# Second layer in fp32r, its bias in a free row of the first, and VectorE's new low parts placed in its turn

## The chip, the cores and the metric

One core of a Trainium2 chip runs the whole program. The metric is the device time of one execution in microseconds. Times in the trace are counted from the first instruction.

## What is computed

A recommendation model's tower over a batch of 2048 samples. The reference, cut to what matters:

```python
e = stack([tbl_t[ids[:, t]] for t in range(26)], axis=1)       # 26 rows of 128 per sample
combined = concatenate([dense[:, None, :], e], axis=1)          # 27 vectors
z = concatenate([dense, upper_triangle(combined @ combined.T)]) # 128 + 351
h = concatenate([z, dense], axis=1)                             # 607
h = maximum(h @ W_top1 + b_top1, 0.0)                           # 512
h = maximum(h @ W_top2 + b_top2, 0.0)                           # 256
y = h @ W_top3                                                  # 1
```

## The kernel before

The batch runs in eight turns of 256 samples (two halves `b` of 128). Ten of the 26 tables are held in SBUF: VectorE compares ids with row numbers to make a one-hot (`make_onehot`, L508, three buffers), TensorE multiplies it with the table (`look_up`, L314, 16 matmuls), and ScalarE moves the result (`move_lookup`). The other 16 tables are gathered from HBM by GpSimd's indirect DMAs (L302) and transposed on TensorE four at a time (`transpose`, L338, packs k = 0 to 3). For each half, `gram` (L365) forms the products of all pairs of vectors in two rounds r of 64 small matmuls each; ScalarE and VectorE move each round into `gsb` (L529, L654 on), two copies each, and nine DMAs (`spread`, L210, one for each triple of columns, `HEIGHT[t]` rows of 1536 bytes) bring the products into `terms`, where the contraction dimension is the partition. The heights add up to 128.

The MLP of turn m runs inside turn m + 1. Layer 1 is already done in three fp32r products: each fp32 operand is a high part (rounded to fp32r) plus a low part (what is left), and high by high, low by high and high by low are added (`layer1`, L376). ScalarE makes `terms_high` (L666), VectorE makes `terms_low` by subtraction (L554). `relu1` (L677) adds the bias `b1s`, clips and writes `h1` in fp32. `layer2` (L396) multiplies `h1` with `w2s` in plain fp32: four chunks k for each of two output chunks c, of which c = 0 comes in two pieces, FIRST and SECOND, between the transposes of the second half. `layer3` (L405) comes after the second half's Gram products. Two banks `psM` carry all of the MLP, so chunk c of layer 1 waits until chunk c - 2 has been moved.

The order on TensorE in a turn: seven lookups, transposes of half 0, the other three lookups, layer 1 chunk 0, Gram of half 0, layer 1 chunks 1 to 3, transposes 0 and 1 of half 1, layer 2 FIRST, transposes 2 and 3, the rest of layer 2, Gram of half 1, layer 3. In the last turn there is no next turn's one-hot; ScalarE runs `high_terms(7, 0)` ahead of `gram(7, 1)`, VectorE `low_terms(7, 0)` and `low_last` likewise, and both wait for the spread of half 0. After the loop the second half's spread goes out on three queues at once: SP has triples 4, 7 and 8, ScalarE 5 and 6, GpSimd 0 to 3. TensorE fills that time with 28 throwaway matmuls (L473), and then layers 1 to 3 of turn 7 follow one another.

In the prologue each table is split into high and low once. ScalarE copies the raw table to `psM` (L631) and VectorE subtracts from there (L545). Each engine works strictly through its own list, and so does each DMA queue.

Of the kernel before, what the change touches and what calls it, by code (L numbers as in the profile page):

```python
# [4 lines left out]
P = 128  # L5
D = 128
BATCH = 2048
TURNS = 8
SPAN = 2 * P
# [8 lines left out]
HOTS = 3  # L18
# [23 lines left out]
assert sum(HEIGHT) == P  # L42
# [17 lines left out]
def build(nc, dense_t, gather_ids, lookup_ids, gather_tables, lookup_tables, w_terms, b1, w2, b2, w3, out):  # L60
# [4 lines left out]
    with ExitStack() as ctx:  # L65
        def sbuf(name, shape, dtype=fp32, stack=ctx):
            return stack.enter_context(nc.sbuf_tensor(name, shape, dtype))
# [4 lines left out]
        def sem(name):  # L72
            return ctx.enter_context(nc.semaphore(name))
# [6 lines left out]
        h1 = sbuf("h1", [P, CHUNKS1, SPAN])  # L80
# [10 lines left out]
        y = sbuf("y", [1, SPAN])  # L91
        w2s = sbuf("w2s", [P, CHUNKS1, HIDDEN2])
        w3s = sbuf("w3s", [P, CHUNKS2])
        b1s = sbuf("b1s", [P, CHUNKS1])
# [7 lines left out]
        onehot = [sbuf(f"onehot{n}", [P, BLOCKS, SPAN], f32r) for n in range(HOTS)]  # L102
        row_number = sbuf("row_number", [P, BLOCKS])
# [36 lines left out]
        low_ready = sem("low_ready")  # L140
        mlp_ready = sem("mlp_ready")
# [53 lines left out]
        def _(sp):  # L195
# [14 lines left out]
            def spread(turn, b, triples=range(TRIPLES)):  # L210

                sp.wait_ge(scalar_gram, turn * 4 + 2 * b + 2)
# [23 lines left out]
            sp.dma_start(w2s[:, :, :], w2.rearrange("(k p) n -> p k n", p=P)).then_inc(constants_in, 16)  # L236
            sp.dma_start(w3s[:, :], w3).then_inc(constants_in, 16)
            sp.dma_start(b1s[:, :], b1).then_inc(constants_in, 16)
# [74 lines left out]
        def _(pe):  # L313
# [62 lines left out]
            def layer1(m, c):  # L376
                if c == 0:
                    pe.wait_ge(high_ready, m * 2 + 2)

                    pe.wait_ge(mlp_moved, m * STEPS)  # L380
                    pe.wait_ge(item_low, ITEMS)
                    pe.wait_ge(constants_in, 16 * 4)
# [12 lines left out]

            def layer2(m, c, chunks):  # L396

                pe.wait_ge(mlp_moved, m * STEPS + max(chunks[-1] + 1, CHUNKS1 - 1 + c))
                for k in chunks:
# [34 lines left out]
            pe.wait_ge(item_low, LOOKUPS)  # L434

# [71 lines left out]
        def _(dve):  # L507
# [21 lines left out]
            def gram(turn, b, first=False):  # L529
                if not first:  # L530

                    dve.wait_ge(spread_in[b], turn * SPREAD)
                for r in range(2):
                    dve.wait_ge(gram_ready, turn * 4 + 2 * b + r + 1)
                    for q in (2, 3):
                        last = move_gram(dve.tensor_copy, b, r, q)
                    last.then_inc(vector_gram, 1)
# [28 lines left out]
            low_table(0)  # L566
            make_onehot(1, 0)
            low_table(1)
            low_table(2)
            gram(0, 0, True)  # L570
# [4 lines left out]
            gram(0, 1, True)  # L575
            make_onehot(1, 2)

            def one_turn(turn, more):
                for u in range(HOTS, LOOKUPS - 1):
                    make_onehot(turn, u)  # L580
                low_terms(turn - 1, 0)
                low_terms(turn - 1, 1)
                make_onehot(turn, LOOKUPS - 1)
                if more:
                    for u in range(HOTS):
                        make_onehot(turn + 1, u)
                gram(turn, 0)
# [6 lines left out]
                gram(turn, 1)  # L594
# [5 lines left out]
            low_last(0, COLS)  # L600

        @block.scalar
        def _(act):
# [50 lines left out]
            def gram(turn, b, first=False):  # L654
                if not first:

                    act.wait_ge(spread_in[b], turn * SPREAD)
                for r in range(2):
                    act.wait_ge(gram_ready, turn * 4 + 2 * b + r + 1)
                    for q in (0, 1):  # L660
                        last = move_gram(lambda to, of: act.activation(to, of, ACT.Copy), b, r, q)  # L661
                    last.then_inc(scalar_gram, 1)
# [24 lines left out]
            def move_y(m):  # L687
                act.wait_ge(mlp_ready, m * STEPS + STEPS)

                act.wait_ge(y_stored, m * 16 + 16)  # L690
                act.activation(y[:, :], psM[0:1, 0, 0:SPAN], ACT.Copy).then_inc(mlp_moved, 1)

            def store_y(m):
                act.wait_ge(mlp_moved, m * STEPS + STEPS)
                act.dma_start(out[:, bass.ds(m * SPAN, SPAN)], y[:, :]).then_inc(y_stored, 16)
# [35 lines left out]
            act.wait_ge(constants_in, 16 * 4)  # L731
            gram(0, 0, True)
# [4 lines left out]
            gram(0, 1, True)  # L737
# [3 lines left out]
            def one_turn(turn, more):  # L741
# [20 lines left out]
                gram(turn, 0)  # L762
# [11 lines left out]
                gram(turn, 1)  # L774
# [74 lines left out]
```

## Time and profile before

| | |
|---|---|
| median of 3 runs | 366.17 us (365.9 to 367.5) |
| the profiled execution | 365.55 us, of which 363.7 us lie between first and last instruction |
| TensorE busy | 94% |
| VectorE, ScalarE, GpSimd busy | 69%, 54%, 70% |
| granted TensorE clock | 1.00 (2.4 GHz) throughout |

A matmul row gives the time from issue to its modelled end, so rows of a stream overlap: what one matmul costs is the distance from one start to the next. A group in the timeline has the start of its first and the end of its last instruction. In the chain of waits each piece has only the time that it adds.

### The profile page before, as it was taken

Reading aid. Unit: us, or ns where it says so; the run is one execution under the profiler, and the core shown is the slowest. Engines: PE = TensorE matmul, PEld = TensorE weight load, DVE = VectorE, ACT = ScalarE, POOL = GpSimd, SP = SyncE. Lnnn points to the kernel's source line nnn. Section 1 sums busy time; section 2 is a strip of 40 time slices with the busy share of each in tenths; the row PEclk is TensorE's granted clock in tenths of the full one; section 3 lists DMA queues with packets and bytes.
Section 4 is the critical chain, followed back from the end, with each engine's and each line's share of the span. In section 5 each row is a group of like instructions: output and inputs, shape, how many; then the busy total and the mean of one; then the engine's idle time right before and its main releaser. Section 6 shows DMA issues by size and latency. Waiting matters only on the chain.

```text
span 363.7 us, 10170 instructions
## 1 busy us (share of the span) xinstructions
PE 342.7 (94%) x4156; PEld 323.5 (89%) x4156; DVE 250.2 (69%) x188; ACT 194.8 (54%) x347; POOL 253.6 (70%) x272
## 2 busy tenths in 40 slices
PE   1987759999999999999999999999999999999997
PEld 0877649999999998999999998999999998999985
DVE  4779778978379673978379773979379673972320
ACT  2398856474445654475445654475445654464423
POOL 6777876877777777777777777777777777775020
DMA  7997323343232523433233523442332523221000
GB/s 225 387 369 217 99 58 91 78 121 85 75 104 86 151 60 100 100 108 94 76 99 85 151 60 101 100 115 87 80 93 87 151 57 103 72 65 45 21 22 0
DMA packets 23179, 38.89 MB, mean 107 GB/s; under 512 B 7156, under 2 KB 12156, under 8 KB 23164
## 3 DMA queue, kind: packets, MB, share of 16 engines
q1 hardware_dynamic: 14627, 21.67, 19.2%
q0 software_dynamic: 8320, 16.83, 17.3%
q10 hardware_dynamic: 217, 0.20, 0.4%
q8 instruction: 8, 0.13, 0.1%
q14 instruction: 7, 0.06, 0.1%
HBM read 35.52 MB, written 0.01 MB: 98 GB/s over the span
## 4 chain that ended last, share of the span: by engine, by line
PE 80%; DVE 6%; ACT 5%; DMA 5%; issue 3%; POOL 0%; SPq 0%; DVEq 0%; ACTq 0%; POOLq 0%
PE psT L334 18%; PE psT L335 17%; PE psT L371 8%; PE psG L371 8%; PE psM L400 8%; DMA ids<-lookup_ids 4%; PE psM L388 4%; PE psM L393 4%; PE psM L389 4%; PE psT L350 4%; PE psG L350 3%; DVE onehot L519 2%; PE psM L408 2%; DVE table_low L545 2%; ACT table_high L621 1%
## 5 line engine op out<-in xcount | busy, mean ns | idle before, releaser
L302 POOL DMA_INDIRECT rows<-tbl,idx x256 | 244.2, 954 | 79.1 <-issue 76.0
L519 DVE TENSOR_TENSOR onehot<-psI,row_number 128x2048 fp32r<-128x2048 f32 x79 | 176.3, 2282 | 31.5 <-ACT psI L613 20.4
L334 PE MATMUL psT<-onehot,table_high 128*128 128x256 f32 x608 | 149.8, 287 | 2.6 <-DVE onehot L519 2.3
L335 PE MATMUL psT<-onehot,table_low 128*128 128x256 f32 x608 | 146.9, 283 | 0.0
L334 PEld LDWEIGHTS psT<-onehot,table_high 128*128 128x128 f32 x608 | 116.2, 191 | 6.7 <-issue 3.5
L335 PEld LDWEIGHTS psT<-onehot,table_low 128*128 128x128 f32 x608 | 116.4, 191 | 0.0
L639 ACT ACTIVATE vecT<-psT 128x256 f32<-128x256 f32 x80 | 51.5, 644 | 60.0 <-PE psT L335 59.9
L497 DVE COPY gsb<-psT 27x432 f32<-27x432 f32 x32 | 19.4, 606 | 30.4 <-PE psT L371 26.0
L371 PEld LDWEIGHTS psT<-vecT 128*64 128x64 f32 x1024 | 31.2, 138 | 6.7 <-issue 4.8
L371 PE MATMUL psT<-vecT 128*64 128x54 f32 x1024 | 33.2, 223 | 3.1 <-ACT vecT L639 1.7
L371 PE MATMUL psG<-vecT 128*64 128x54 f32 x1024 | 33.1, 222 | 0.1
L613 ACT ACTIVATE psI<-ids 128x512 f32<-128x512 int32 x39 | 26.2, 673 | 12.7 <-DMA ids<-lookup_ids 8.9
L371 PEld LDWEIGHTS psG<-vecT 128*64 128x64 f32 x1024 | 31.5, 138 | 0.3 <-issue 0.2
L400 PE MATMUL psM<-h,w2s 128*128 128x256 f32 x128 | 30.1, 379 | 0.0
L388 PE MATMUL psM<-terms_high,w_high 128*128 128x256 f32 x112 | 28.7, 288 | 0.0
L661 ACT ACTIVATE gsb<-psT 27x432 f32<-27x432 f32 x32 | 16.6, 520 | 22.2 <-PE psT L371 20.4
L389 PE MATMUL psM<-terms_high,w_low 128*128 128x256 f32 x112 | 27.9, 282 | 0.0
L679 ACT ACTIVATE h<-psM,b1s 128x256 f32<-128x256 f32 x30 | 14.2, 472 | 22.6 <-PE psM L393 20.6
L400 PEld LDWEIGHTS psM<-h,w2s 128*128 128x128 f32 x128 | 23.2, 190 | 2.5
L331 PE MATMUL psT<-onehot,raw_table 128*128 128x256 f32 x64 | 15.9, 411 | 8.6 <-DVE onehot L519 8.1
L497 DVE COPY gsb<-psG 27x432 f32<-27x432 f32 x32 | 19.4, 606 | 6.1 <-PE psG L371 5.6
L527 DVE COPY vecT<-psT 128x512 f32<-128x512 f32 x16 | 11.4, 714 | 17.5 <-PE psT L350 17.5
(68 smaller groups left out, 326.0 us busy)
## 6 DMA issues: line engine op xcount, KB each, us to landing
ids<-lookup_ids SPq DMA_DIRECT2D x39, 256.0 KB, 3.9
raw_table<-tbl SPq DMA_DIRECT2D x10, 512.0 KB, 10.5
rows<-tbl,idx POOLq DMA_INDIRECT x256
raw_w<-w_terms SPq DMA_DIRECT2D x5, 256.0 KB, 7.8
terms<-dense_t SPq DMA_DIRECT2D x8, 128.0 KB, 2.5
terms<-gsb SPq DMA_DIRECT2D x16, 39.0 KB
terms<-gsb SPq DMA_DIRECT2D x16, 36.0 KB
w2s<-w SPq DMA_DIRECT2D x1, 512.0 KB
```

The source lines that it names most:

```text
L302: pool.indirect_dma_start(out=rows[b][:, s, :], out_offset=None, in_=table, in_offset=bass.IndirectOffsetOnAxis(ap=idx[:, 2 * turn + b, s: ...
L334: pe.matmul(o, table_high[u][:, k, :], hot, start=k == 0, stop=False)
L335: last = pe.matmul(o, table_low[u][:, k, :], hot, start=False, stop=k == BLOCKS - 1)
L350: last = pe.transpose(pack_bank(b, k)[:, s * P:(s + 1) * P], rows[b][:, k * PACK + s, :], ident[:, :])
L371: last = pe.matmul(gram_banks(r)[64 * t:64 * t + 64, h, g * 2 * VECTORS:(g + 1) * 2 * VECTORS], vecT[:, at:at + 2, :].rearrange("d s v -> ...
L388: pe.matmul(o, w1_high[:, j, w], terms_high[:, :, j, :], start=j == 0, stop=False)
L389: pe.matmul(o, w1_low[:, j, w], terms_high[:, :, j, :], start=False, stop=False)
L400: last = pe.matmul(psM[:, c % 2, 0:SPAN], w2s[:, k, c * P:(c + 1) * P], h1[:, k, :], start=k == 0, stop=k == CHUNKS1 - 1)
L497: return move(gsb[ROWS * b:ROWS * b + VECTORS, :, at:at + PAIRS].rearrange("f v (h g) -> f v h g", h=2), gram_banks(r)[ROWS * q:ROWS * q + ...
L519: dve.tensor_tensor(onehot[u % HOTS][:, :, :], (psM[:, 0, 0:SPAN] if first and u == 0 else psI[n][:, u % 2, :]) .unsqueeze(1).to_broadcast ...
L613: act.activation(psI[q % 2][:, 0:n, :], ids[q % 2][:, 0:n, :], ACT.Copy).then_inc(ids_spread[q % 2], 1)
L639: act.activation(vecT[:, :, 1 + GATHERS + u], psT[:, u % 2, 0:SPAN], ACT.Copy)\
```

## The change

Layer 2 becomes three fp32r products as layer 1 is. ScalarE writes `h1_high`, a rounded ReLU without bias, and VectorE takes the low part with one instruction that reads the bank again: `max(bank, 0) - h1_high`. The bank is free, and `mlp_moved` counts, only after VectorE's instruction. The bias of layer 1 moves into a row of the weights whose partner in `terms` is 1.0: the heights of the triples now add up to 126, triple 5 has 17 rows for 18 and triple 7 has 23 for 24. W2 is split into high and low in the prologue. VectorE's list in a turn is rearranged. The output row `y` moves into a free partition of `gsb`, and GpSimd's descriptor scratch is halved to 4096 bytes.

```diff
-HEIGHT = [2, 5, 8, 11, 14, 18, 20, 24, 26]
+HEIGHT = [2, 5, 8, 11, 14, 17, 20, 23, 26]
+BIAS_ROW = sum(HEIGHT)
...
-                    last = pe.matmul(psM[:, c % 2, 0:SPAN], w2s[:, k, c * P:(c + 1) * P], h1[:, k, :],
-                                     start=k == 0, stop=k == CHUNKS1 - 1)
+                    pe.matmul(o, w2_high[:, k, w], h1_high[:, k, :], start=k == 0, stop=False)
+                    pe.matmul(o, w2_low[:, k, w], h1_high[:, k, :], start=False, stop=False)
+                    last = pe.matmul(o, w2_high[:, k, w], h1_low[:, k, :], start=False, stop=k == CHUNKS1 - 1)
...
+            def low_h1(m, c, bank=None):
+
+                dve.wait_ge(h1_high_ready, m * CHUNKS1 + c + 1)
+                dve.scalar_tensor_tensor(h1_low[:, c, :], psM[:, c % 2, 0:SPAN] if bank is None else bank, 0.0,
+                                         h1_high[:, c, :].bitcast(fp32), ALU.max, ALU.subtract).then_inc(mlp_moved, 1)
...
+            dve.memset(terms[P - 32:P, :, 0:COLS, :], 1.0).then_inc(bias_row_ready, 1)
...
             low_table(0)
+            dve.wait_ge(w2_high_ready, 1)
+            dve.tensor_tensor(w2_low[:, :, :], raw_w2[:, :, :], w2_high[:, :, :].bitcast(fp32), ALU.subtract)\
+               .then_inc(w2_low_ready, 1)
             make_onehot(1, 0)
...
                 if more:
-                    for u in range(HOTS):
-                        make_onehot(turn + 1, u)
-                gram(turn, 0)
+                    make_onehot(turn + 1, 0)
+                low_h1(turn - 1, 0)
+                if more:
+                    make_onehot(turn + 1, 1)
+                gram(turn, 0, 0)
+                low_h1(turn - 1, 1)
+                gram(turn, 0, 1)
+                low_h1(turn - 1, 2)
+                low_h1(turn - 1, 3)
                 for k in V_PACKS[1]:
                     pack(turn, 1, k)
+                if more:
+                    make_onehot(turn + 1, 2)
...
             low_last(0, COLS)
+            for c in range(CHUNKS1):
+                low_h1(TURNS - 1, c, last_bank(c))
...
-                act.activation(h1[:, c, :], psM[:, c % 2, 0:SPAN] if bank is None else bank, ACT.Relu, bias=b1s[:, c:c + 1])\
-                   .then_inc(mlp_moved, 1)
+                act.activation(h1_high[:, c, :], psM[:, c % 2, 0:SPAN] if bank is None else bank, ACT.Relu).then_inc(h1_high_ready, 1)
...
             high_item(RAW - 1)
+
+            act.wait_ge(w2_in, 16)
+            act.activation(w2_high[:, :, :], raw_w2[:, :, :], ACT.Copy).then_inc(w2_high_ready, 1)
```

## Rows read from the trace of the kernel before

**Rows 1.** The page: the span, and the DMA rate in 40 slices.

```profile
span 363.7 us, 10170 instructions
...
GB/s 225 387 369 217 99 58 91 78 121 85 75 104 86 151 60 100 100 108 94 76 99 85 151 60 101 100 115 87 80 93 87 151 57 103 72 65 45 21 22 0
```

**Rows 2.** Engines' busy time by stretch, one turn: start:end, length, busy and instructions, clock.

```profile
222.00:263.00 41.00, 41.00 (x524) 39.30 (x522) 29.70 (x23) 21.68 (x41) 30.95 (x33) 1.00 0.35 96
```

**Rows 3.** Timeline of TensorE in turn 3: start, length, engine, line, work.

```profile
131.11 0.28 PE L388 MATMUL psM<-terms_high,w_high 128*128 128x256 f32 x1
```

**Rows 4.** The chain that ended last, the same stretch: start, time added, work.

```profile
130.80 0.48 PE psM L393 x4
...
133.59 0.86 PE psM L400 x4
...
135.33 2.59 PE psM L400 x12
```

**Rows 5.** Timeline of TensorE where fp32 transposes are followed by an fp32r lookup.

```profile
115.27 1.03 PE L350 MATMUL psG<-ident,rows 128*128 128x128 f32 x8
...
116.26 0.28 PE L335 MATMUL psT<-onehot,table_low 128*128 128x256 f32 x1
```

**Rows 6.** Timeline of VectorE in turn 3, from the next turn's one-hots on.

```profile
123.55 6.69 DVE L519 TENSOR_TENSOR onehot<-psI,row_number 128x2048 fp32r<-128x2048 f32 x3 [2.92 <-ACT psI L613]
...
133.63 0.72 DVE L527 COPY vecT<-psT 128x512 f32<-128x512 f32 x1 [0.88 <-PE psT L350]
```

**Rows 7.** Timeline of ScalarE in turn 3: the ReLU of layer 1's chunk 1.

```profile
129.88 0.47 ACT L679 ACTIVATE h<-psM,b1s 128x256 f32<-128x256 f32 x1 [0.56 <-PE psM L393]
```

**Rows 8.** Instructions grouped by line and shape: count, busy us, mean ns of one.

```profile
L554 DVE TENSOR_TENSOR terms_low<-terms,terms_high 128x512 fp32r<-128x512 f32 x15 | 9.7, 682 | 2.9 <-ACT terms_high L666 2.9
```

**Rows 9.** Timelines of the prologue: ScalarE, VectorE and TensorE around the insertion.

```profile
39.54 2.06 ACT L621 ACTIVATE table_high<-raw_table 128x1024 fp32r<-128x1024 f32 x2
...
42.63 2.29 DVE L519 TENSOR_TENSOR onehot<-psI,row_number 128x2048 fp32r<-128x2048 f32 x1 [2.25 <-ACT psI L613]
...
49.85 1.06 PE L350 MATMUL psT<-ident,rows 128*128 128x128 f32 x8 [2.06 <-DVE gsb L497]
```

**Rows 10.** Timelines: VectorE's `table_low`, gathers beside it and beside `terms_low`, the last gather.

```profile
39.17 1.21 DVE L545 TENSOR_TENSOR table_low<-psM,table_high 128x1024 fp32r<-128x1024 f32 x1
...
39.49 0.94 POOL L302 DMA_INDIRECT rows<-tbl,idx  x1 [0.30 <-issue]
...
158.24 1.34 POOL L302 DMA_INDIRECT rows<-tbl,idx  x1 [0.30 <-issue]
...
332.48 0.94 POOL L302 DMA_INDIRECT rows<-tbl,idx  x1 [0.30 <-issue]
```

**Rows 11.** Timelines of the last turn: ScalarE, VectorE, TensorE and the SP queue.

```profile
333.01 1.22 DVE L497 COPY gsb<-psG 27x432 f32<-27x432 f32 x2 [0.57 <-PE psG L371]
...
334.31 0.67 SPq L190 DMA_DIRECT2D terms<-gsb  x1
...
334.62 0.47 ACT L679 ACTIVATE h<-psM,b1s 128x256 f32<-128x256 f32 x1 [0.56 <-PE psM L393]
...
339.04 1.04 PE L350 MATMUL psT<-ident,rows 128*128 128x128 f32 x8
...
343.08 0.62 ACT L666 ACTIVATE terms_high<-terms 128x512 fp32r<-128x512 f32 x1
...
346.59 1.23 DVE L497 COPY gsb<-psG 27x432 f32<-27x432 f32 x2 [0.57 <-PE psG L371]
```

**Rows 12.** DMA packets in two windows, one transfer each: 339.45:339.8 (18 rows), 341.8:342.2 (26).

```profile
DMA packets 27, 0.03 MB, mean 79 GB/s; under 512 B 9, under 2 KB 27, under 8 KB 27
...
DMA packets 39, 0.04 MB, mean 100 GB/s; under 512 B 13, under 2 KB 39, under 8 KB 39
...
q1 hardware_dynamic: 39, 0.04, 39.5%
```

**Rows 13.** The chain that ended last, between the last Gram product and the last layers.

```profile
350.03 1.92 DMA terms<-gsb
```

More of the change, by code:

```diff
@@ L36 @@
 PLACE_SAMPLE = [64 * (p // 64) + 32 * (p % 2) + p % 64 // 2 for p in range(P)]
-HEIGHT = [2, 5, 8, 11, 14, 18, 20, 24, 26]
+HEIGHT = [2, 5, 8, 11, 14, 17, 20, 23, 26]
 TRIPLES = len(HEIGHT)
 OFFSET = [sum(HEIGHT[:t]) for t in range(TRIPLES)]
-assert sum(HEIGHT) == P
+BIAS_ROW = sum(HEIGHT)
+assert BIAS_ROW < P
 COLS = 3
@@ L57, with build @@
 SPLIT_AT = [SPLIT_ORDER.index(n) for n in range(ITEMS)]
-def build(nc, dense_t, gather_ids, lookup_ids, gather_tables, lookup_tables, w_terms, b1, w2, b2, w3, out):
+def build(nc, dense_t, gather_ids, lookup_ids, gather_tables, lookup_tables, w_terms, w2, b2, w3, out):
     fp32, f32r, i32 = mybir.dt.float32, mybir.dt.float32r, mybir.dt.int32
@@ L79, in build @@
         w1_low = sbuf("w1_low", [P, TERMS, HIDDEN1], f32r)
-        h1 = sbuf("h1", [P, CHUNKS1, SPAN])
+        h1_high = sbuf("h1_high", [P, CHUNKS1, SPAN], f32r)
+        h1_low = sbuf("h1_low", [P, CHUNKS1, SPAN], f32r)
         terms_high = sbuf("terms_high", [P, 2, TERMS, P], f32r)
@@ L90, in build @@
         terms = sbuf("terms", [P, 2, TERMS, P])
-        y = sbuf("y", [1, SPAN])
-        w2s = sbuf("w2s", [P, CHUNKS1, HIDDEN2])
+        w2_high = sbuf("w2_high", [P, CHUNKS1, HIDDEN2], f32r)
+        with ExitStack() as early:
+            raw_w2 = sbuf("raw_w2", [P, CHUNKS1, HIDDEN2], stack=early)
+        w2_low = sbuf("w2_low", [P, CHUNKS1, HIDDEN2], f32r)
         w3s = sbuf("w3s", [P, CHUNKS2])
-        b1s = sbuf("b1s", [P, CHUNKS1])
         b2s = sbuf("b2s", [P, CHUNKS2])
@@ L140, in build @@
         low_ready = sem("low_ready")
+        bias_row_ready = sem("bias_row_ready")
+        w2_in = sem("w2_in")
+        w2_high_ready = sem("w2_high_ready")
+        w2_low_ready = sem("w2_low_ready")
+        h1_high_ready = sem("h1_high_ready")
         mlp_ready = sem("mlp_ready")
@@ L210, in spread @@
             def spread(turn, b, triples=range(TRIPLES)):
+                if turn == b == 0:
+                    sp.wait_ge(bias_row_ready, 1)
                 sp.wait_ge(scalar_gram, turn * 4 + 2 * b + 2)
@@ L527, in pack, with gram @@
                 dve.tensor_copy(*pack_places(b, k)).then_inc(vector_packs, 1)
-            def gram(turn, b, first=False):
-                if not first:
+            def gram(turn, b, r, first=False):
+                if r == 0 and not first:
                     dve.wait_ge(spread_in[b], turn * SPREAD)
[L533 to L537, printed above, removed]
+                dve.wait_ge(gram_ready, turn * 4 + 2 * b + r + 1)
+                for q in (2, 3):
+                    last = move_gram(dve.tensor_copy, b, r, q)
+                last.then_inc(vector_gram, 1)
             def low_table(n):
@@ L569, in _ @@
             low_table(2)
-            gram(0, 0, True)
+            for r in range(2):
+                gram(0, 0, r, True)
             low_table(3)
@@ L574, in _ @@
             make_onehot(1, 1)
-            gram(0, 1, True)
+            for r in range(2):
+                gram(0, 1, r, True)
             make_onehot(1, 2)
@@ L593, in one_turn @@
                     low_last(COLS, TERMS)
-                gram(turn, 1)
+                for r in range(2):
+                    gram(turn, 1, r)
             with dve.Fori(1, TURNS - 1) as turn:
@@ L652, in pack, with gram @@
                 act.activation(*pack_places(b, k), ACT.Copy).then_inc(scalar_packs, 1)
-            def gram(turn, b, first=False):
-                if not first:
+            def gram(turn, b, r, first=False):
+                if r == 0 and not first:
                     act.wait_ge(spread_in[b], turn * SPREAD)
[L658 to L662, printed above, removed]
+                act.wait_ge(gram_ready, turn * 4 + 2 * b + r + 1)
+                for q in (0, 1):
+                    last = move_gram(lambda to, of: act.activation(to, of, ACT.Copy), b, r, q)
+                last.then_inc(scalar_gram, 1)
             def high_terms(m, b):
@@ L690, in move_y @@
                 act.wait_ge(y_stored, m * 16 + 16)
-                act.activation(y[:, :], psM[0:1, 0, 0:SPAN], ACT.Copy).then_inc(mlp_moved, 1)
+                act.activation(y, psM[0:1, 0, 0:SPAN], ACT.Copy).then_inc(mlp_moved, 1)
             def store_y(m):
                 act.wait_ge(mlp_moved, m * STEPS + STEPS)
-                act.dma_start(out[:, bass.ds(m * SPAN, SPAN)], y[:, :]).then_inc(y_stored, 16)
+                act.dma_start(out[:, bass.ds(m * SPAN, SPAN)], y).then_inc(y_stored, 16)
             act.sem_inc(y_stored, 16)
@@ L730, in _ @@
             raw_to_bank(2)
-            act.wait_ge(constants_in, 16 * 4)
-            gram(0, 0, True)
+            act.wait_ge(constants_in, 16 * 2)
+            for r in range(2):
+                gram(0, 0, r, True)
             raw_to_bank(3)
@@ L736, in _ @@
             spread_ids(1, 2)
-            gram(0, 1, True)
+            for r in range(2):
+                gram(0, 1, r, True)
             for n in range(LOOKUPS, ITEMS):
@@ L761, in one_turn @@
                 relu1(turn - 1, 0)
-                gram(turn, 0)
+                for r in range(2):
+                    gram(turn, 0, r)
                 for c in range(1, CHUNKS1):
@@ L773, in one_turn @@
                     high_last_dense()
-                gram(turn, 1)
+                for r in range(2):
+                    gram(turn, 1, r)
                 move_y(turn - 1)
@@ L822 @@
             w_terms[OFFSET[t] + f, j] = w1[row_of_pair[u, v]]
+    w_terms[BIAS_ROW, 0] = inputs["b_top1"]
     w_terms[:, COLS] = w1[:D]
@@ L841 @@
           give("w_terms", w_terms),
-          give("b1", np.asarray(inputs["b_top1"]).reshape(CHUNKS1, P).T),
           give("w2", inputs["W_top2"]),
```

11 lines of the change are left out of this document (7 added, 4 removed).

## Prediction

> **What bounds the kernel now.** I read the page first, then busy time by turn, then the timelines of one middle turn, of the prologue and of the last turn. In a middle turn TensorE is busy for all of 41.00 us at full clock, VectorE for 29.70, GpSimd for 30.95 [rows 2]: what TensorE does not have to do there comes off the time, as long as nobody makes it wait. That holds for turns 1 to 7. It does not hold in the prologue, where TensorE waited 2.06 us for VectorE at 49.85 [rows 9], nor after TensorE's Gram products of turn 7, where the chain runs over VectorE's last move, the DMAs and the last layers [rows 11, 13]. The change takes work from TensorE and gives work to the two places where TensorE is not the bound, so the sum has two signs. It is made against the profiled execution (span 363.7 us [rows 1], 365.55 us in all, 0.62 us under the median of 366.17); the difference that comes out is added to the median.
>
> **Layer 2 on TensorE: -0.57 us a turn.** The reader is to see that the eight fp32 matmuls of a turn stand as 4 + 12 records and add 0.86 + 2.59 = 3.45 us to the chain [rows 4], 0.43 us a matmul. One fp32r matmul of the same 128x256 shape costs 0.12 us (four in 0.48 [rows 4]), so three products cost 0.36 and 24 of them 2.88 us. Changing from fp32 transposes to fp32r costs nothing extra: eight transposes take 0.88 us (135.33 less 133.59 + 0.86 [rows 4]), and the second lookup matmul behind such a group starts 0.99 us after the group began [rows 5], 0.88 + 0.12. Six full turns (1 to 6) give 6 x 0.57 = **-3.4 us**. Turn 7 is treated below.
>
> The Trainium skill (FP8 and Floating Point Precision, section TensorE Precision Notes) says that true fp32 takes four passes through the array. The trace disagrees in size: 0.43 us is 3.6 passes of 0.12. By four passes the gain would be 0.96 us a turn; I go by the rows.
>
> **Does TensorE wait for the low parts?** The longest new path is chunk 1 to chunk 3 of layer 1. `relu1` of chunk 1 runs from 129.88 for 0.47 us [rows 7] and TensorE starts chunk 3 at 131.11 [rows 3]. VectorE's `low_h1` stands between them now. No row shows this instruction; two-input VectorE instructions of 512 and 1024 columns take 0.682 and 1.21 us [rows 8, 10], which extended to 256 columns is 0.41. From above it is bounded by 0.72 us, a PSUM copy of twice the size [rows 6], from below by zero. With 0.41 and some 0.1 us of hand-over on each side it ends at 130.35 + 0.1 + 0.4 + 0.1 = 130.95: 0.15 us in time. VectorE itself is there early enough: two one-hots (6.69 / 3 = 2.23 us each, from 123.55 [rows 6]), `low_h1(0)` and one Gram move of 1.22 end at 129.7. The pack behind `low_h1(3)` starts about 0.1 us later than at 133.63 [rows 6]; it was done at 134.35 and transposes k = 3, which want it, came some 0.4 us after that (half of the 0.88 behind 134.45 [rows 4], less the pipeline's 0.15) and come 0.15 us earlier now. So each turn has two margins near zero. I take 0.05 us of stall a turn, **+0.3 us**, and keep 0 and 1.2 (0.2 a turn) as ends. Behind the waiting `low_h1(1)` on VectorE stands the move of Gram round 1; in a middle turn that move ends near 132.1, no later than now (one-hot 2 ended at 123.55 + 6.69 = 130.24 [rows 6], and two rounds of 1.22 came behind it), so the spread behind it on SP is not late. One-hot 2 moves behind the packs, about 136 to 138.2; the next turn's third lookup wants it: nothing.
>
> GpSimd keeps its pace of one gather per 0.94 + 0.30 us. The last one ends at 333.4 [rows 10] and is wanted by the transposes at 339.04 + 0.43 [rows 11]: 6 us, of which TensorE's gain takes 3.4. I allow 1.5 for landing, so about 1 us of cover stays; were it gone, each further 1 us costs 1 us. VectorE's two-input instruction from SBUF lengthens the gather beside it from 0.94 to 1.34 us; `low_h1` has one input in PSUM like L545, beside which a gather stays at 0.94 [rows 10]. Halving the descriptor scratch I cost at nothing, as never more than two gathers are in flight; the trace shows no price for less.
>
> **Prologue: +1.2 us.** ScalarE has no idle time around 41.6, where its two table splits (2.06 us, 1.03 each [rows 9]) end and the split of W2, of the same shape, is put in. VectorE's `low` of W2 waits for that and takes about 1.2 (L545's size [rows 10]): it ends at 41.6 + 1.0 + 0.1 + 1.15 = 43.85, where one-hot (1, 0) started at 42.63 before [rows 9]. Everything behind it is a chain of low tables, Gram moves and packs, to TensorE's wait at 49.85. Hence +1.2, ends 0.8 and 1.5. GpSimd's weight split follows by as much. The memset of the bias row lies in VectorE's idle time before the first one-hot; the waits for it and for W2 are met long before: nothing. One small DMA less on SP: nothing.
>
> **Turn 7 gives its gain back: +1.9 us.** With no next one-hots, VectorE moves Gram round 1 at 333.01 as soon as it is there, and SP's spread starts at 334.31 [rows 11]. Now `low_h1(1)` is ahead of that move, and it waits for a ReLU that ends at 334.62 + 0.47 = 335.09 [rows 11]: 335.2 + 0.4 + 1.25 = 336.85, so SP starts **2.6 us later**. The last of its nine transfers was over at 342.2 [rows 12], and ScalarE read it at 343.08 [rows 11], 0.9 us of slack. On ScalarE and VectorE `high_terms(7, 0)` and `low_terms(7, 0)` stand ahead of the moves of the last Gram products, so these wait now. To this comes the transfer shape.
>
> **The heights 17 and 23.** The reader is to see two packet counts: 18 rows went as 27 packets, 9 of them small, 26 rows as 39 with 13 small [rows 12]. One small packet closes each share, so 18 rows were on 9 engines and 26 on 13: the largest divisor up to 16. 17 and 23 have none but 1. I take it that all 17, and all 23, rows queue on a single engine.
>
> The Trainium skill says the same (DMA: Bandwidth & Descriptors, section Why a DMA increments its semaphore by 16 and not by 1): the number of engines is the largest one up to 16 that divides the slowest dimension, and 127 partitions all land on one. The trace agrees as far as it goes.
>
> A row of 1536 bytes keeps an engine busy for 0.395 x 0.4 x 16 / 26 = 0.097 us [rows 12]; at the fastest rate on the page, 387 GB/s over 16 engines [rows 1], it would be 0.064. I take 0.08, since both were measured on other patterns. Then in turn 7's first spread 17 rows take 1.4 and 23 rows 1.8 us; triple 7, issued 1.5 us after triple 5, ends with triple 8's share behind it 0.9 us later than now (0.4 to 1.3). ScalarE can read at 342.2 + 2.6 + 0.9 = 345.7; then `high_terms` 0.62, VectorE's two low parts 0.9 and two Gram rounds of 1.23: 345.7 + 0.65 + 0.9 + 2.5 = 349.7, where it ended at 346.59 + 1.23 = 347.82 [rows 11]. That is **+1.9** (1.4 to 2.7), and turn 7's own 0.57 us on TensorE vanishes in it. In middle turns ScalarE reads a spread only after seven lookups of 1.92 us (16 x 0.12), 13.4 us, and one lasts 342.2 - 334.3 = 7.9: covered.
>
> **Last spread: +1.1 us.** Triple 5 goes out on ScalarE's queue and triple 7 on SP's, and both stand on the same single engine if it is always the first: 17 + 2 + 23 + 2 + 1 = 45 rows from about 349.67 on. At 0.064, 0.08 and 0.097 us they end at 352.55, 353.3 and 354.0, where the spread was over at 350.03 + 1.92 = 351.95 [rows 13]. So +0.6, +1.3, +2.1; if the shares of two queues lie on two engines, +0.2. I take **+1.1**.
>
> **Last layers: -0.3 us.** Layer 2 saves 0.57, but must wait for `low_h1(2)` at its start, about 0.25. Ends -0.55 and +0.1.
>
> **Sum:** -3.4 + 0.3 + 1.2 + 1.9 + 1.1 - 0.3 = **+0.8 us**, 367.0 for the median. All low ends: -3.4 + 0 + 0.8 + 1.4 + 0.2 - 0.55 = -1.5; all high ends: -3.4 + 1.2 + 1.5 + 2.7 + 2.1 + 0.1 = +4.2.
>
> **The rivals.** (a) *The rows of 17 and 23 are spread like the others, or stacking them is free.* Then ScalarE reads at 344.8, VectorE ends at 348.8 (+1.0 for +1.9) and the last spread costs nothing: -3.4 + 0.3 + 1.2 + 1.0 - 0.3 = -1.2, **365.0**. For it: packets of one engine may overlap more than I think. Against: the packet counts. (b) *Slower: TensorE waits for VectorE in every turn.* If `low_h1` takes 0.7 us as the PSUM copy does, chunk 3 waits 0.2 and the pack behind two low parts another 0.2, 0.4 x 6 = 2.4 for 0.3, turn 7 another 0.3, the last layers 0.3: +3.5, **369.7**. It decides from about 0.55 us per `low_h1` on. Against: VectorE's rows scale with the columns. (c) *Stacked rows at 0.097 us or more*: turn 7 +2.7, last spread +2.1, in all +2.6 and up to +3.5, **369.2**. For it: the busy share of the packets; against: those packets disturb one another. (d) *The change does what it says and nothing else*: the whole of 8 x 0.57 comes off and prologue and last turn hide their additions: -4.6, **361.6**. For it: TensorE is busy everywhere in turns. Against: the rows of turn 7 have no cover for 2.6 us.
>
> **How the numbers follow.** The sum 0.58, its own range 365.3 to 368.6; (a) 0.13; (b) 0.10; (c) 0.16; (d) 0.03. The range of 8 in 10 goes from 364.2 to 369.8. 0.5%, about what a measurement can tell from no change, is 1.8 us: faster means below 364.3, slower above 368.0. Faster: (d) and a quarter of (a), with a little of the sum: 0.10. Slower: (b), (c) and a tenth of the sum: 0.32. Same: 0.58.
>
> **What the changed profile would show.** Right: about 40.4 us from one turn's first lookup to the next, layer 2 as 6 + 18 records of 0.12 us distance; one-hot (1, 0) at 43.85; `low_h1` rows of 0.4 us; in turn 7 SP's first spread DMA 2.6 us behind the second Gram round's old place, and ScalarE's L666 of that turn waiting for a DMA; transfers of 17 and 23 rows with a single small packet each, and a last spread that needs over 5 us from VectorE's last move. Wrong: turns still of 41 us with TensorE waiting for VectorE on L388 or L350 (rival b), 17 small packets for 17 rows (rival a), GpSimd's gathers over 1.25 us apart, or a granted clock under 1.00 near the end.

## The result, and the profile after

| | before | after |
|---|---|---|
| median, 20 runs each | 366.97 us (365.04 to 368.82) | 369.56 us (367.19 to 373.22) |
| profiled execution | 365.55 us, span 363.7 | 369.52 us, span 367.7 |
| its granted clock, mean | 1.00 | 0.986 |

The ratio is 1.0081, with a 95% interval of 1.0061 to 1.0101: **slower by 0.8%**. Here and below a ratio leaves out executions that lie over 1.5% above the fastest of the same kernel, and a median does not. The forecast was +0.8 us, or 0.2%, with "same" the likeliest outcome. The time lies inside the stated range, 0.24 us under its upper end, and outside the sum's own range of 365.3 to 368.6; that the change is slower was missed. The two spans differ by 4.0 us, the medians by 2.6: the profiled execution of before ran at full clock and lies 1.4 us under its median. Of 53 further runs of before, 23 kept a mean clock of 1.00; of the 26 of the changed kernel none did. At equal mean clock the changed kernel is still slower: 368.2 against 366.5 at 0.991, 370.6 against 368.1 at 0.986. So some 2 us remain that a lower mean clock does not explain.

The page of the changed kernel: its span and the two new kinds of instruction.

```profile
span 367.7 us, 10357 instructions
...
L576 DVE SCALAR_TENSOR_TENSOR h_low<-psM,h_high 128x256 fp32r<-128x256 f32 x30 | 12.7, 423 | 19.5 <-ACT h_high L718 19.3
L718 ACT ACTIVATE h_high<-psM 128x256 fp32r<-128x256 f32 x30 | 11.5, 384 | 25.1 <-PE psM L406 21.6
```

Busy time by stretch, the columns as in [rows 2]: two stretches of the prologue, one turn, one of the last layers.

```profile
45.54:48.95 3.41, 3.41 (x71) 3.41 (x69) 2.25 (x3) 1.99 (x3) 2.49 (x4) 0.50 0.25 66
55.78:59.19 3.41, 3.41 (x70) 3.41 (x68) 1.80 (x1) 0.60 (x1) 2.58 (x3) 0.50 0.31 84
184.06:224.38 40.32, 40.32 (x525) 39.24 (x524) 31.24 (x27) 21.15 (x41) 30.31 (x33) 1.00 0.35 97
356.15:359.56 3.41, 3.41 (x18) 3.41 (x17) 0.42 (x1) 0.74 (x2) 0.00 (x0) 0.50 0.00 0
```

A turn from first lookup to first lookup has 40.32 us, and TensorE is busy in all of it. In three other stretches the clock is at its lower level, 1.2 GHz.

Timeline of TensorE, changed kernel: prologue, start of turns 1 and 7, one layer 2, the end.

```profile
44.45 2.80 PE L384 MATMUL psT<-vecT 128*64 128x54 f32 x64 [2.63 <-ACT vecT L679]
...
50.59 1.06 PE L363 MATMUL psT<-ident,rows 128*128 128x128 f32 x8 [0.65 <-DVE gsb L514]
...
55.62 3.56 PE L384 MATMUL psT<-vecT 128*64 128x54 f32 x64 [0.96 <-DVE vecT L544]
...
61.03 0.39 PE L347 MATMUL psT<-onehot,table_high 128*128 128x256 f32 x1
...
172.84 0.28 PE L401 MATMUL psM<-terms_high,w_high 128*128 128x256 f32 x1
...
176.86 0.28 PE L416 MATMUL psM<-h_high,w_low 128*128 128x256 f32 x1
176.98 0.28 PE L417 MATMUL psM<-h_low,w_high 128*128 128x256 f32 x1
...
305.05 0.39 PE L347 MATMUL psT<-onehot,table_high 128*128 128x256 f32 x1
...
348.60 3.59 PE L490 MATMUL psT<-onehot,table_high 128*128 128x256 f32 x28 [0.17 <-DVE gsb L514]
355.48 0.39 PE L496 MATMUL psM<-terms_high,w_high 128*128 128x256 f32 x1 [3.29 <-ACT terms_high L714]
...
361.40 0.39 PE L415 MATMUL psM<-h_high,w_high 128*128 128x256 f32 x1
...
364.53 1.23 PE L424 MATMUL psM<-h,w3s 128*1 128x256 f32 x4
```

Rows of the same view of the kernel before that did not stand above, for the same points.

```profile
43.84 2.08 PE L371 MATMUL psT<-vecT 128*64 128x54 f32 x64 [1.71 <-ACT vecT L639]
...
54.56 2.08 PE L371 MATMUL psT<-vecT 128*64 128x54 f32 x64 [0.96 <-DVE vecT L527]
...
58.94 0.38 PE L334 MATMUL psT<-onehot,table_high 128*128 128x256 f32 x1
...
306.47 0.39 PE L334 MATMUL psT<-onehot,table_high 128*128 128x256 f32 x1
...
352.62 0.38 PE L479 MATMUL psM<-terms_high,w_high 128*128 128x256 f32 x1
...
357.02 3.62 PE L400 MATMUL psM<-h,w2s 128*128 128x256 f32 x16
360.57 1.23 PE L408 MATMUL psM<-h,w3s 128*1 128x256 f32 x4
```

VectorE of the changed kernel: prologue, turn 3, turn 7.

```profile
42.25 1.23 DVE L592 TENSOR_TENSOR w_low<-raw_w,w_high 128x1024 fp32r<-128x1024 f32 x1 [2.17 <-ACT w_high L764]
43.39 2.29 DVE L536 TENSOR_TENSOR onehot<-psI,row_number 128x2048 fp32r<-128x2048 f32 x1
...
172.02 0.42 DVE L576 SCALAR_TENSOR_TENSOR h_low<-psM,h_high 128x256 fp32r<-128x256 f32 x1 [0.49 <-ACT h_high L718]
...
334.09 1.22 DVE L514 COPY gsb<-psG 27x432 f32<-27x432 f32 x2
...
347.23 1.23 DVE L514 COPY gsb<-psG 27x432 f32<-27x432 f32 x2
```

ScalarE and SP of the changed kernel.

```profile
41.12 1.10 ACT L764 ACTIVATE w_high<-raw_w 128x1024 fp32r<-128x1024 f32 x1
42.06 0.66 ACT L679 ACTIVATE vecT<-psT 128x256 f32<-128x256 f32 x1
...
344.38 0.63 ACT L705 ACTIVATE terms_high<-terms 128x512 fp32r<-128x512 f32 x1 [3.21 <-DMA terms<-gsb]
...
354.91 0.52 ACT L714 ACTIVATE terms_high<-terms 128x384 fp32r<-128x384 f32 x1 [7.14 <-DMA terms<-gsb]
```

```profile
335.39 15.54 SPq L202 DMA_DIRECT2D terms<-gsb  x12
```

ScalarE of the kernel before, its read after the last spread.

```profile
352.04 0.52 ACT L675 ACTIVATE terms_high<-terms 128x384 fp32r<-128x384 f32 x1 [4.00 <-DMA terms<-gsb]
```

DMA packets over 353.5:354.95 in 40 slices of 0.036 us, and the q1 share over 352.5:353.9.

```profile
DMA  0101001101010000000000000000000000000000
...
q1 hardware_dynamic: 21, 0.03, 5.8%
```

DMA packets by queue at the start of the last spread, changed kernel (q1 is SP's queue, q10 ScalarE's, q0 GpSimd's): SP's over 349.8:350.86, then all that were sent over 350.86:351.32.

```profile
q1 hardware_dynamic: 26, 0.02, 8.7%
...
q10 hardware_dynamic: 29, 0.03, 23.5%
q0 software_dynamic: 30, 0.01, 9.9%
```

From these rows the 4.0 us close, cut at the places at which the prediction cut them:

| stretch | predicted | measured | from |
|---|---|---|---|
| to the first lookup of turn 1 | +1.2 | +2.1 | 61.03 - 58.94 |
| turns 1 to 6 | -3.4 + 0.3 | -3.5 | 305.05 - 61.03 against 306.47 - 58.94 |
| turn 7 to VectorE's last move | +1.9 | +2.1 | 348.46 - 305.05 against 347.82 - 306.47 |
| last spread, to ScalarE's read | +1.1 | +2.2 | 354.91 - 348.46 against 352.04 - 347.82 |
| last layers | -0.3 | +1.1 | 367.7 - 354.91 against 363.7 - 352.04 |

VectorE's last move ends at 347.23 + 1.23 = 348.46; ScalarE's read of before came at 352.04, where [rows 13] had landed. The rows that the prediction names turn 3 (123 to 136 us of the kernel before) belong to turn 2, counted as here with turn 7 the last; the rows of the changed kernel at 172 to 177 us are of turn 3. The order in a turn is the same, so the margins can be compared. Three terms missed: the spread, the prologue and the last layers.

### The profile page after: what moved, and what is told of

Read it like the earlier page. It is cut to its first block, busy times and chain, and to the rows that moved or that the text cites. A ratio compares the mean times of both kernels' runs of the same rounds, so it can differ in the third digit from the quotient of the medians.

```text
span 367.7 us, 10357 instructions
## 1 busy us (share of the span) xinstructions
PE 343.1 (93%) x4220; PEld 328.4 (89%) x4220; DVE 265.1 (72%) x222; ACT 192.5 (52%) x348; POOL 253.6 (69%) x272
## 4 chain that ended last, share of the span: by engine, by line
PE 78%; ACT 6%; DVE 6%; DMA 4%; issue 4%; SPq 2%; POOL 0%; DVEq 0%; ACTq 0%; POOLq 0%
PE psT L347 18%; PE psT L348 17%; PE psT L384 9%; PE psG L384 8%; PE psM L401 4%; PE psM L406 3%; PE psM L402 3%; PE psT L363 3%; PE psG L363 3%; DVE onehot L536 3%; DMA raw_table<-tbl 2%; DMA terms<-gsb 2%; PE psM L415 2%; PE psM L424 2%; PE psM L416 2%
## 5 line engine op out<-in xcount | busy, mean ns | idle before, releaser
L384 PE MATMUL psT<-vecT 128*64 128x54 f32 x1024 | 35.7, 231 | 3.9 <-ACT vecT L679 2.6
L384 PEld LDWEIGHTS psT<-vecT 128*64 128x64 f32 x1024 | 33.6, 145 | 6.3 <-issue 3.5
L384 PE MATMUL psG<-vecT 128*64 128x54 f32 x1024 | 33.9, 226 | 0.0
L384 PEld LDWEIGHTS psG<-vecT 128*64 128x64 f32 x1024 | 32.6, 142 | 0.0
L576 DVE SCALAR_TENSOR_TENSOR h_low<-psM,h_high 128x256 fp32r<-128x256 f32 x30 | 12.7, 423 | 19.5 <-ACT h_high L718 19.3
L718 ACT ACTIVATE h_high<-psM 128x256 fp32r<-128x256 f32 x30 | 11.5, 384 | 25.1 <-PE psM L406 21.6
L700 ACT ACTIVATE gsb<-psG 27x432 f32<-27x432 f32 x32 | 16.7, 522 | 12.2 <-PE psG L384 12.0
L344 PEld LDWEIGHTS psT<-onehot,raw_table 128*128 128x128 f32 x64 | 13.2, 209 | 10.6 <-issue 8.0
```

The source lines that it names most:

```text
L344: last = pe.matmul(o, raw_table[u][:, k, :], hot.bitcast(fp32), start=k == 0, stop=k == BLOCKS - 1)
L384: last = pe.matmul(gram_banks(r)[64 * t:64 * t + 64, h, g * 2 * VECTORS:(g + 1) * 2 * VECTORS], vecT[:, at:at + 2, :].rearrange("d s v -> ...
```

## The experiments

The theory after reading the two traces: 17 and 23 rows each go over one DMA engine and cost some 2 us in the last spread; the longer idle of TensorE then lets its clock fall; the prologue pays for W2; turn 7 pays for its order; the turns gain in full. The rivals: the gain of the turns is smaller than it looks and the spread's delay is the low parts' fault; or the clock alone made the difference.

**The heights alone, in the kernel before.**

```diff
-HEIGHT = [2, 5, 8, 11, 14, 18, 20, 24, 26]
+HEIGHT = [2, 5, 8, 11, 16, 17, 20, 23, 26]
```

> The kernel before with one edit: the heights are [2, 5, 8, 11, 16, 17, 20, 23, 26] (17 for 18, 23 for 24, 16 for 14 so that they still add up to 128). Theory (a transfer of 17 or 23 rows stands on one DMA engine, and TensorE's clock falls in the longer wait): the last spread takes about 6.4 us from VectorE's last move instead of 4.1, the clock is at half for one stretch of the last layers, +1 us more: 2.5 to 3.7 us slower than before, ratio 1.007 to 1.010. Rival (the low parts of layer 2 make the end late and the heights are harmless): within 0.2% of before.

Measured 369.23 us, ratio 1.0102 (1.0047 to 1.0158); at a mean clock of 1.00 367.48 (3 runs) against 365.36 (11 runs), +2.1 us. VectorE's timeline, then ScalarE's:

```profile
345.79 1.23 DVE L497 COPY gsb<-psG 27x432 f32<-27x432 f32 x2 [0.57 <-PE psG L371]
```

```profile
353.44 0.52 ACT L675 ACTIVATE terms_high<-terms 128x384 fp32r<-128x384 f32 x1 [6.20 <-DMA terms<-gsb]
```

From the last move to the read it is 353.44 - 347.02 = 6.4 us, where before had 4.2 and the changed kernel 6.45. Nothing of layer 2 was changed here, so the heights alone make this delay. (Triple 4 has 16 rows for 14 too, one row for each of two more engines.) Rival (a) falls. One part of the expectation missed: TensorE had idled 2.34 us before the last layers, its clock stayed up, and layer 1 took 4.4 us. The heights alone did not bring the half clock.

**The changed kernel with heights 18 and 24** (the bias of layer 1 is left out, since no row is free for it).

```diff
-HEIGHT = [2, 5, 8, 11, 14, 17, 20, 23, 26]
+HEIGHT = [2, 5, 8, 11, 14, 18, 20, 24, 26]
...
-BIAS_ROW = sum(HEIGHT)
...
-    w_terms[BIAS_ROW, 0] = inputs["b_top1"]
```

> The changed kernel with the old heights, 18 and 24, which leaves no row for the bias: layer 1's bias is left out. Theory: the last spread is back at about 4.1 us, TensorE's clock stays up in the last layers and the first spread of turn 7 is 0.7 us shorter: 3.5 to 4.5 us faster than the changed kernel, ratio to before 0.996 to 1.000. Rival (heights harmless): ratio to before stays near 1.008.

Measured 364.80, ratio 0.9963 (0.9933 to 0.9994). VectorE's timeline, and the end of the last spread in the chain of waits:

```profile
345.96 1.23 DVE L512 COPY gsb<-psG 27x432 f32<-27x432 f32 x2
```

```profile
351.45 0.53 ACT terms_high L712
```

VectorE's last move ended at 347.19, the read came 4.3 us later. TensorE had idled 1.11 us, its clock stayed up, and layer 1 took 4.4 us (352.02 to 356.46). With even transfers the change is a small gain, 0.4%, of which turn 7 and the prologue still take their part.

**Without W2's low part** (layer 2 uses the high part of W2 twice; ScalarE makes it later, between two raw tables).

```diff
-                    pe.matmul(o, w2_low[:, k, w], h1_high[:, k, :], start=False, stop=False)
+                    pe.matmul(o, w2_high[:, k, w], h1_high[:, k, :], start=False, stop=False)
...
-            act.wait_ge(w2_in, 16)
-            act.activation(w2_high[:, :, :], raw_w2[:, :, :], ACT.Copy).then_inc(w2_high_ready, 1)
...
             raw_to_bank(1)
+            act.wait_ge(w2_in, 16)
+            act.activation(w2_high[:, :, :], raw_w2[:, :, :], ACT.Copy).then_inc(w2_high_ready, 1)
             raw_to_bank(2)
...
-            dve.wait_ge(w2_high_ready, 1)
-            dve.tensor_tensor(w2_low[:, :, :], raw_w2[:, :, :], w2_high[:, :, :].bitcast(fp32), ALU.subtract)\
-               .then_inc(w2_low_ready, 1)
```

> The changed kernel without VectorE's split of W2: the low part of W2 is left out (its high part is used twice), and ScalarE makes the high part between its copies of raw tables 1 and 2, where it waited before. Theory (prologue: 1.2 us of work on the path, and about 0.9 us of half clock that the longer gaps bring): turn 1 starts at 59.0 instead of 61.0, 2 us faster than the changed kernel, ratio to before 1.002 to 1.004. Rival (the clock falls in the prologue for another reason, such as the work at its start): the half-clock stretches near 45 and 56 us stay, and only 1.2 us are gained, ratio 1.004 to 1.006.

Measured 368.19, ratio 1.0048 (1.0018 to 1.0077). Its interval takes in both expectations, so the median does not tell them apart; the trace does. Timeline of TensorE:

```profile
57.70 0.39 PE L347 MATMUL psT<-onehot,table_high 128*128 128x256 f32 x1
```

Turn 1 starts at 57.70, 3.3 us before the changed kernel's 61.03, with no stretch at 1.2 GHz in the prologue. Of these, 1.5 us are there at one-hot (1, 0), which starts at 41.91 for 43.39: VectorE's `low` of W2, and 0.4 from loads that came earlier in this execution (a table split at 38.47 for 38.86). Another 1.5 lie in the Gram products of half 1, 3.87 us at full clock for 5.41; the last 0.3 lie between transposes and products.

**The last turn in before's order** (Gram round 1 is moved ahead of `low_h1(1)` in turn 7 alone).

```diff
-                low_h1(turn - 1, 1)
+                if more:
+                    low_h1(turn - 1, 1)
                 gram(turn, 0, 1)
+                if not more:
+                    low_h1(turn - 1, 1)
```

> The changed kernel with one edit in the last turn alone: VectorE moves round 1 of half 0's Gram products ahead of the low part of layer 1's chunk 1. Theory: SP's first spread of turn 7 starts 2.5 us earlier, ScalarE no longer waits 3.2 us for it, VectorE's last move ends 2 us earlier: 367.5, ratio to before 1.002 to 1.004. Rival (that wait is hidden behind TensorE's own work): ratio stays near 1.008.

Measured 367.51, ratio 1.0004 (0.9970 to 1.0039); the interval takes in the expected 1.002 to 1.004. Timelines of SP and VectorE, and ScalarE's piece of the chain:

```profile
332.89 15.54 SPq L202 DMA_DIRECT2D terms<-gsb  x12
```

```profile
344.72 1.23 DVE L514 COPY gsb<-psG 27x432 f32<-27x432 f32 x2
```

```profile
352.31 0.53 ACT terms_high L717
```

SP starts 2.5 us earlier, VectorE's last move ends 2.5 us earlier (345.95). The spread is as slow as in the changed kernel (6.4 us). TensorE had idled 2.45 us instead of 3.29, its clock stayed up, and layer 1 took 4.4 us where the changed kernel took 5.9. So in this profile the order on VectorE went along with the clock as well; whether the median gained by it, the interval does not tell.

**More throwaway matmuls.** `WARM` from 28 to 56.

> The changed kernel with 56 throwaway matmuls instead of 28 ahead of the last layers, 3.4 us more of them, about as long as TensorE stood idle there. Theory (the last layers ran 1.5 us longer because TensorE stood idle for 3.4 us and its clock went to half): the last layer 1 takes 4.4 us again instead of 5.9; ratio to before falls from 1.008 to 1.003 or 1.005. Rival (the clock falls there whatever TensorE does before): ratio stays at 1.008, or rises if the matmuls end too late.

Measured 368.74, ratio 1.0081 (1.0051 to 1.0111); the changed kernel, run again beside it:

> The changed kernel itself, on the same chip as the three above. All theories: ratio to before 1.006 to 1.010, turns of 40.3 us.

370.03, ratio 1.0102 (1.0057 to 1.0147). The medians differ by 1.3 us, the intervals overlap. The expected ratio of 1.003 to 1.005 was missed: 1.0081 is what the rival said. The timeline of TensorE with 56:

```profile
348.75 6.95 PE L490 MATMUL psT<-onehot,table_high 128*128 128x256 f32 x56 [0.17 <-DVE gsb L514]
```

TensorE is busy up to the read, the clock stays at 1.00 there, and layer 1 takes 4.43 us, against 5.9 in the changed kernel and in its repetition. This one profile bears the mechanism out; its worth in the median is not shown. W2's `low` took 2.71 us in this execution instead of 1.23, with GpSimd's split of the weights and a gather beside it; the cause was not isolated.

**All three one-hots ahead of the low parts**, as before's list had them.

```diff
                 if more:
-                    make_onehot(turn + 1, 0)
+                    for u in range(HOTS):
+                        make_onehot(turn + 1, u)
                 low_h1(turn - 1, 0)
-                if more:
-                    make_onehot(turn + 1, 1)
...
-                if more:
-                    make_onehot(turn + 1, 2)
```

> The changed kernel with all three one-hots of the next turn ahead of the low parts, as they stood ahead of the Gram moves before; the Gram moves and low parts keep their order. Theory (the low part of chunk 0 frees the bank for chunk 2, so VectorE's order matters): the low part of chunk 0 ends near 130.7 in turn 3 and TensorE waits 1 to 1.5 us a turn, six turns: 6 to 8 us slower than the changed kernel, ratio to before 1.024 to 1.031. Rival (TensorE has enough other work between): no difference from the changed kernel.

Measured 377.27, ratio 1.0295 (1.0263 to 1.0328), as expected. The chain in turn 3:

```profile
174.48 2.20 DVE onehot L536
176.68 0.42 DVE h_low L576
...
177.15 0.39 PE psM L401
```

Now TensorE waits for `low_h1(0)`, which stands behind the third one-hot. This is what rival (b) feared, by another cause: turns 1 to 6 take 251.4 us (62.77 to 314.17), 7.4 more than the changed kernel's 244.0, or 1.2 a turn. The new order on VectorE is what the gain per turn hangs on.

**23 rows alone, in the kernel before.**

```diff
-HEIGHT = [2, 5, 8, 11, 14, 18, 20, 24, 26]
+HEIGHT = [2, 5, 8, 11, 14, 18, 20, 23, 27]
```

> The kernel before with one edit: triple 7 has 23 rows for 24 and triple 8 has 27 for 26 (27 has the divisor 9). So 18 rows are sent in shares as before and only 23 stand on one engine. Theory (the rows of both queues add up on the same engine, at 0.087 us a row as the trace of the changed kernel has it): 23 + 3 + 2 + 2 + 1 = 31 rows instead of 45, 1.2 us less than with both heights: from VectorE's last move to ScalarE's read 5.1 us, where it was 4.2 before and 6.4 with both; ratio 1.001 to 1.005. Rival (the two stacks run beside each other on different engines and 23 rows alone set the end): 6.3 us as with both, ratio as with both, 1.007 or more.

Measured 369.32, ratio 1.0098 (1.0067 to 1.0130). VectorE's timeline and the chain:

```profile
347.64 1.23 DVE L497 COPY gsb<-psG 27x432 f32<-27x432 f32 x2 [0.55 <-PE psG L371]
```

```profile
354.67 0.53 ACT terms_high L675
```

354.67 - 348.87 = 5.8 us, between the two expectations: the 23 rows make 1.6 of the 2.2 (triple 8, now 27 rows on 9 engines, was changed with them), and 17 rows beside them the rest. The packets were over 5.2 us behind the move (354.04), 0.3 sooner than with both heights, so the count of 31 rows for 45 was no guide. The ratio is the rival's, above the 1.001 to 1.005 of the theory: it stands for 3.3 us, twice what the spread explains. All four runs had a mean clock under 1.00, and in the profiled one a stretch at 1.2 GHz lies in the prologue, from 50.53, where nothing was changed.

**All remedies together**, which leave nothing out: 17, 20, 24 and 26 rows and the bias in row 127; ScalarE's queue takes triples 4 and 6; the last turn in before's order; W2's high part between the raw tables, its low part in VectorE's idle time of turn 1.

```diff
-HEIGHT = [2, 5, 8, 11, 14, 17, 20, 23, 26]
+HEIGHT = [2, 5, 8, 11, 14, 17, 20, 24, 26]
...
-        ACT_TRIPLES, POOL_TRIPLES = [5, 6], [0, 1, 2, 3]
+        ACT_TRIPLES, POOL_TRIPLES = [4, 6], [0, 1, 2, 3]
...
-            def one_turn(turn, more):
+            def one_turn(turn, more, split=False):
...
                 make_onehot(turn, LOOKUPS - 1)
+                if split:
+                    dve.wait_ge(w2_high_ready, 1)
+                    dve.tensor_tensor(w2_low[:, :, :], raw_w2[:, :, :], w2_high[:, :, :].bitcast(fp32), ALU.subtract)\
+                       .then_inc(w2_low_ready, 1)
...
-            with dve.Fori(1, TURNS - 1) as turn:
+            one_turn(1, True, True)
+            with dve.Fori(2, TURNS - 1) as turn:
...
```

> The changed kernel with four edits that leave nothing out: triple 7 has 24 rows again (the heights add up to 127 and the bias has row 127); in the last spread ScalarE sends triples 4 and 6 and SP 5, 7 and 8, so that the 17 rows that stay on one engine go out first; in the last turn VectorE moves Gram round 1 ahead of the low part of chunk 1; W2's high part is made where ScalarE waited (between raw tables 1 and 2) and its low part in VectorE's idle time of turn 1. Theory: what the three side effects took comes back, turns stay at 40.3 us: 3.5 to 5 us faster than before, ratio 0.986 to 0.991. Rival (GpSimd's gathers or something else become the bound as soon as the end is earlier): not more than 1.5 us faster than before, ratio over 0.996.

Measured 362.26 us, ratio 0.9900 (0.9864 to 0.9936): **1.0% faster than before, 2% faster than the change as made**, as expected. VectorE's timeline, and the chain:

```profile
42.96 2.29 DVE L536 TENSOR_TENSOR onehot<-psI,row_number 128x2048 fp32r<-128x2048 f32 x1 [2.25 <-ACT psI L658]
...
79.63 1.22 DVE L612 TENSOR_TENSOR w_low<-raw_w,w_high 128x1024 fp32r<-128x1024 f32 x1
...
343.42 1.23 DVE L514 COPY gsb<-psG 27x432 f32<-27x432 f32 x2 [0.57 <-PE psG L384]
```

```profile
349.29 0.53 ACT terms_high L719
```

W2's low part is in idle time at 79.63, and one-hot (1, 0) stands at 42.96 instead of 43.39. From last move to read it is 349.29 - 344.65 = 4.6 us. Five of its six runs kept a mean clock of 1.00. Its spread is still 0.4 us longer than before's 4.2, which is the price of the 17 rows that stay.

## Why the prediction was right and wrong

- **Layer 2, -0.57 us a turn: right.** Layer 2's matmuls stand 0.12 us apart in the rows. Turns 2 to 6 took 40.95 us each before and 40.3 to 40.7 after, and turns 1 to 6 gave 3.5 us. The prediction read 0.43 us as 3.6 passes of 0.12 and as a disagreement with four. The rows at the lower clock say otherwise: there the fp32r matmuls of layer 1 stand 0.213 us apart (three in 0.64 in the chain, from 356.60), which by an estimate is 0.107 at full clock, and four of those are 0.43. So four passes fit, and it is the fp32r matmul that costs a little more than one, 0.12.
- **Stall by the low parts, +0.3: nothing.** `low_h1` took 0.423 us for the 0.41 extrapolated from two sizes. The ReLU without its bias tensor took 0.384 instead of 0.47 [rows 7], which I had not counted. `low_h1(1)` ended at 172.44 and chunk 3 came at 172.84, 0.4 us after it; 0.15 was foreseen, with the hand-over already taken off. By the Trainium skill (VectorE: DVE Perf Modes, section The TRN2 errata — SBUF-src ops pay a fixed extra latency per instruction) a two-input fp32 add of N columns takes (N + 151) / 0.96 ns, stated for 512 and 2048. For 256 that gives 424 ns as an estimate; the trace agrees, with 423 for this instruction, which reads one operand from PSUM.
- **GpSimd: right.** A gather kept its 0.95 us.
- **Turn 7, +1.9: right**, +2.1. SP's first spread came 335.39 - 334.31 [rows 11] = 1.1 us later, and with the 1.4 us by which turn 7 began earlier 2.5, for 2.6; without the new order these 2.5 us come back (the last turn in before's order).
- **The last spread, +1.1: wrong, +2.2, above its upper end of +2.1.** The end of the packets came where it was foreseen, 5.5 us behind VectorE's last move (353.99 - 348.46), but by two errors that cancel. The 17 rows began 1.45 us behind the move (349.91) for the 1.85 taken. From there to the last packet the 45 rows took 4.1 us, 0.09 us a row for the 0.08 taken: 0.065 for an undisturbed row, as at the end, where SP's packets (20 rows and a small one in 1.4 us) keep 5.8% of 16 engines busy, 0.93 of one, and more earlier on, while the other transfers ran beside it. What made the term too small were two other errors. I compared that end of packets with a landing, 351.95, though before's packets had ended at 351.56; and I took 0.2 off for a case, two queues on two engines, in which the spread would have ended little later than before. From the last packet to ScalarE's read it is 0.92 us here and 0.48 before, so the landing itself took longer too.
- **One engine for 17 and 23 rows: right.** Thirteen of the fourteen rows of SP's triple 4 had gone out by 350.86, each with its small packet (26 on q1), and none went in the next 0.46 us. The fourteenth went at 351.33, as soon as the last of ScalarE's 17 rows was over (351.26), and triple 7's 23 rows began at 351.40. In the kernel before all fourteen went within 0.3 us. So the 17 rows held up SP's share on their engine and the 23 rows behind it. They were nearly through by then, and that is why leaving them out brought the packets' end only 0.3 us forward (5.2 for 5.5). The Trainium skill (DMA: Bandwidth & Descriptors, section Why a DMA increments its semaphore by 16 and not by 1) says that a transfer on fewer engines takes the lowest-numbered ones on these two queues. The trace agrees in so far as both transfers, and a share of triple 4, stood on one and the same engine; it does not number them.
- **The prologue, +1.2: wrong, +2.1.** The added work on VectorE's chain was foreseen well: one-hot (1, 0) came 43.39 - 42.63 [rows 9] = 0.76 us later and the transposes 50.59 - 49.85 = 0.74, in an execution whose table split came 0.31 earlier (38.86 for 39.17 [rows 10]), so it added 1.05 to 1.1. What I did not follow is ScalarE's list: `w_high` (1.10 us) stands ahead of the lookup's move at 42.06, for which TensorE waits, so its idle grew from 1.71 to 2.63 us. A stretch of 1.2 GHz began 1.1 us behind it; it came there in four of the six profiles with 2.6 us of idle, and in none of the five with 1.7. This one was hidden but for 0.3: ScalarE's move of the slowed Gram products, and the pack behind it, came later, and the distance from these transposes to the next products grew from 4.7 to 5.0 us, as in its repetition and with the last turn in before's order, which had the stretch too; with 18 and 24 rows, which had none there, it stayed at 4.7. The second stretch, from 55.78, fell on the Gram products of half 1: they took 61.03 - 55.62 = 5.41 us for before's 4.38, +1.0. Four other profiles have 3.87 there at full clock, so the stretch itself cost up to 1.5.
- **The last layers, -0.3: wrong, +1.1.** Layer 2 did save 0.4 (3.13 for 3.55). But layer 1 took 5.92 us for 4.40, most of it at 1.2 GHz. Before, 28 throwaway matmuls reached up to the read; now TensorE idled 3.29 us. Of the eleven profiles, the four with 3.07 to 3.29 us of idle here had the lower clock behind it, the changed kernel, its repetition, the kernel without W2's low part and the one with one-hots first; the seven others, with at most 2.45 us or none, did not. The idle has two sources. The heights alone made 2.34 us of it, and the changed kernel with the last turn in before's order 2.45; the clock stayed up in both. The prediction named a clock under 1.00 near the end as what would refute it, but gave it neither a term nor a chance.

The steps that failed are therefore these: the last spread was priced at +1.1 us and took +2.2, because an end of packets was set against a landing, 0.2 was taken off for a case that did not hold, and the landing itself took 0.4 longer; and TensorE's clock was put at nothing, though the longer idle before the last layers brought a stretch at 1.2 GHz that cost 1.5 us there, and another of 1.0 lay in the prologue. Together these are 3.6 us over the sum, and the turns' larger gain gave 0.4 back. That the time still fell inside the range owes to the width of the range.

Of the rivals, (a) fell by the heights alone; (b) did not come, though the one-hots ahead of the low parts show what it would cost; (c) came nearest for the last spread, +2.2 for its +2.1 and 0.09 us a row for its 0.097, but 0.4 of that is the longer landing, and its +2.7 in turn 7 was 2.1; (d) was false, yet most of it could be had: the remedies together bring 3.8 us of its 4.6.

## What to carry to other kernels

Look at the partition count of each DMA before shaping data to free a row: a height of 17 or 23, which no number up to 16 but 1 divides, puts a whole transfer on one engine, and where nothing hides it, that can take back most of what the arithmetic saved: 2.2 us here, and 1.5 more by the clock, against 3.5 in the turns. One free row would have been enough for the bias; 24 rows could stay. Work that a loop hides must be placed anew in the prologue and in the last turn, on each engine's list, because there the same instruction stands ahead of what everybody waits for. Where a wait for a transfer grows, ask what covers TensorE's idle time, and price the next work at both clock levels.

## What the runs showed that was not expected

- A transfer of 23 rows of 1536 bytes on one engine delayed the reader by 1.6 us, 17 and 23 rows by 2.2, and the time from last packet to reader grew with it, 0.48 to 0.63 and 0.92 us.
- TensorE's clock went to 1.2 GHz in single stretches; layer 1 of the last turn lost 1.5 us by one (356.15:359.56), the Gram products of the prologue 1.0 to 1.5 by another (55.78:59.19). Whether it falls in the prologue changes from run to run of the same kernel. What makes it fall at 55.8 us, behind idle times of at most 1.2 us, stays open.
- An ACTIVATE with Relu on 128x256 took 0.384 us without a bias tensor (fp32r output) and 0.473 with one (fp32 output).
